# Reordering the four instruction queues around the block inverse of a gated delta rule layer

## The chip, the cores and the metric

One core of a Trainium2 chip runs the whole kernel. The metric is the device time in microseconds (us). The compute engines are TensorE (PE), VectorE (DVE), ScalarE (ACT) and GpSimd (POOL); SyncE (SP) issues every DMA of this kernel. Each engine works through its own list of instructions in order and waits on semaphores, so an instruction that waits holds up all that stand behind it on its engine.

## The reference, cut to what matters

```
# x: (16, 128, 256); 16 k/q heads, 32 v heads, head size 128
mixed = silu(conv4(x @ w_qkv)); q, k, v = split(mixed); z = x @ w_z
beta = sigmoid(x @ w_b); g = -exp(A_log) * softplus(x @ w_a + dt_bias)
q = l2norm(q) / sqrt(128); k = l2norm(k)
for t in range(128):                 # per batch and v head, S is 128x128
    S = S * exp(g[t])
    delta = (v[t] - k[t] @ S) * beta[t]
    S = S + outer(k[t], delta)
    o[t] = q[t] @ S
x = layernorm(x + (rmsnorm(o * silu(z)) * norm_w) @ w_out)
x = layernorm(x + cross_attention(x, ctx))
x = layernorm(x + moe(x))            # 7 experts, top 2, and a shared one
```

Only the first of the three parts, the recurrence, is touched by the change.

## The kernel before, in words

The recurrence over 128 positions is written as dense algebra: with L the strictly lower part of the decayed key products, delta is (I + L)^-1 applied to v. The inverse T of a 128x128 unit lower triangular matrix is built from its four 32x32 diagonal blocks, which VectorE inverts for 32 matrices at a time (the "solve"), and from products on TensorE that join 32-blocks to 64 and 64-blocks to 128.

Work runs in 64 steps n = 0..63, each a k/q head (n // 4) and a group of four batches (n % 4), and ten more steps that drain the pipeline. One step works on several stages at once:
- n: convolution taps of k and q (`kq_tap`, VectorE), their SiLU (L805, ScalarE), the key products (L1660, TensorE), decayed on VectorE (`products`, L1164). `store_x(n)` writes the diagonal blocks to DRAM.
- Once in four steps, `load_x(j)` brings 32 matrices' blocks back side by side into X; `inverse(j)` on VectorE starts in step n = 4(j+1). It is a generator of 40 pieces; `pump(room)` gives it room in ns at several places of a step, and each piece is charged the planner's cost (150 + 1.05 per element for a product, 180 + 1.72 for a sum). Where n % 4 == 3 a `pump(50000)` behind the last tap of v flushes what is left. It starts behind the norm transposes (`norms_tr`, TensorE) and `norm_sums` (L1211 and on, VectorE).
- Once in four steps (wn = n - 7 a multiple of 4, so n % 4 == 3) the inverse TI is stored (`store_t`, L338), its block-transposed copy TM is made on ScalarE (L854) and stored (`store_tn`, L344). `load_ta(wn)` (three loads, L353) and `load_tt(wn)` (four loads, L365) spread them for each step, into TA and TTF. `load_ta` of a new group waits until the tn store has landed.
- vn = n - 8: v projection (`v_proj`), taps (`v_tap`), SiLU (L861), transposes (L1682), and the first joining products: u1 from TA (L1607), negated and copied by ScalarE (L799), then t64 and tt64 from TTF (L1616, L1622), copied by ScalarE (L809, L813).
- m = n - 9: z projection (`z_proj`) and `z_silu`, the 128-blocks, `deltas` (L1564), their copies (L869), `outputs` (L1578), `gate` (L1185), `squares` (L730).
- k = n - 10: `og_sums` (L1461), their transposes, output projection, `y_head`, `y_add`.

The banks of PSUM tie the stages: `kq_proj(n+1)` writes banks 0 and 1, which VectorE reads until tap 3 of v; the v transposes write banks 4 and 5, which the delta copies read until then. `load_rows(n+3)` brings the decay rows (2 loads of 256 KB) that GpSimd works on two steps ahead. The order of the instructions on each engine is written out by hand in the loops over n.

Of the kernel before, what the change touches and what calls it, by code (L numbers as in the profile page):

```python
# [6 lines left out]
NSTEP = 4 * HK  # L7
LAG3, LAG4 = 9, 10
EARLY = 8
# [17 lines left out]
INV_OPS = 41  # L27
# [91 lines left out]
def decoder_layer(nc, x, ctx_kv, conv_w, w_qkv, w_z, w_b, w_a, w_out, dt_bias, a_log, norm_w,  # L119
# [5 lines left out]
    ACT = mybir.ActivationFunctionType  # L125
# [3 lines left out]
    with st:  # L129
# [146 lines left out]
        with nc.Block() as block:  # L276
            @block.sync
            def _(sp):
# [55 lines left out]
                def store_t(j):  # L334
                    sp.wait_ge(sem["inv"], INV_OPS * (j + 1))
                    if j >= 2:
                        sp.wait_ge(sem["ld_tt"], 256 * (j - 1))
                    sp.dma_start(tt_scr[j % 2].rearrange("c i s t -> (c i) (s t)"), at(TI, 0, full)).then_inc(sem["st_t"], 16)  # L338
# [69 lines left out]
                for n in range(NT):  # L408
# [12 lines left out]
                    if 0 <= wn < NSTEP and wn % 4 == 0:  # L421
                        store_t(wn // 4)
                        store_tn(wn // 4)
                        load_ta(wn)
                    if wn == 0:
                        load_tt(0)
                    if n < NSTEP:
                        store_x(n)
                    if n + 3 < NSTEP:
                        load_rows(n + 3)  # L430
                    if 0 < wn < NSTEP:
                        load_tt(wn)
                    if n < NSTEP and n % 4 == 3:
                        load_x(n // 4)
# [236 lines left out]
            def _(act):  # L671
# [109 lines left out]
                for n in range(NT):  # L781
# [12 lines left out]
                    if s3:  # L794
                        z_silu(m, 0)
# [5 lines left out]
                    if s3:  # L801
                        z_silu(m, 1)
# [8 lines left out]
                    if sv:  # L811
                        act.wait_ge(sem["t64"], vn + 1)
                        act.activation(at(TA, 0, [[64, 8], [1, 32]], 32, 32), ps(6, 256, [[1, 256]], 32, 32),  # L813
                                       ACT.Copy).then_inc(sem["t64_sb"], 1)
                    if s1 and sv and vn % 4 == 3:
                        split_hi("v", W_V, vn // 4 + 1)
# [35 lines left out]
                    if 0 <= wn < NSTEP and wn % 4 == 0:  # L852
                        act.wait_ge(sem["inv"], INV_OPS * (wn // 4 + 1))
                        act.activation(at(TM, 0, [[1, 32], [32, 32]]), at(TI, 0, [[32, 32], [1, 32]]), ACT.Copy).then_inc(sem["tn"], 1)  # L854
# [4 lines left out]
                    if sv:  # L859
                        act.wait_ge(sem["v_conv"], 6 * vn + 6)  # L860
                        act.activation(at(A2, 0, full), at(A2, 0, full), ACT.Silu).then_inc(sem["v_silu"], 1)  # L861
                    if s3:
                        if s4:
                            act.wait_ge(sem["og_mm"], k + 1)
                        if 0 <= k < NSTEP - 2:
                            act.wait_ge(sem["y_add"], k + 1)
                        for i in range(2):
                            act.wait_ge(sem["d_mm"], 2 * m + 1 + i)
                            act.activation(at(DL, i * 512, [[1, 512]]), ps(4 + i), ACT.Copy).then_inc(sem["delta"], 1)  # L869
# [74 lines left out]
            def _(dve):  # L944
# [277 lines left out]
                for n in range(NT):  # L1222
# [20 lines left out]
                    pump((1500 if n % 4 == 0 else 4300) if EARLY <= n < NSTEP else 0 if n == NSTEP else 5000 // rate)  # L1243
# [166 lines left out]
            def _(pe):  # L1410
# [173 lines left out]
                for n in range(NT):  # L1584
# [11 lines left out]
                    if s3:  # L1596
                        z_proj(m, 1)
                    if s4:
                        og_sums_tr(k)
# [10 lines left out]
                    if sv:  # L1610
                        v_proj(vn, 0)
# [13 lines left out]
                    if n % 4 == 0 and 4 <= n <= NSTEP:  # L1625
                        norms_tr(n // 4 - 1)
                    if sv:
                        v_proj(vn, 1)
# [197 lines left out]
```

## Time and profile before

| what | value |
|---|---|
| time, median of 3 runs | 2233.39 us (2230.86 to 2234.28) |
| the profiled execution's own time | 2234.28 us |
| its span, first to last instruction | 2232.4 us |
| mean granted TensorE clock | 0.965 |
| PE busy | 2020.2 us (90%) |
| DVE busy | 1787.1 us (80%) |
| ACT busy | 1458.0 us (65%) |
| POOL busy | 872.1 us (39%) |
| loop with all stages (158 to 1466 us of the span) | 1308 us, PE busy 1257.2, DVE busy 1178.4 |

The clock column of the profile is the share of 2.4 GHz that TensorE was granted; 0.5 is 1.2 GHz. The busy time of a matmul includes its passage through the array, so that matmuls back to back overlap in the rows. In the rows below a time in square brackets is idle time ahead of an instruction and who ended it; all times count from the span's start.

### The profile page before, as it was taken

The numbers are of one execution on the slowest core, as the hardware profiler recorded it, in microseconds if no ns is written. First come the engines' busy times: TensorE is split into PE (matmuls) and PEld (weight loads), VectorE is DVE, ScalarE is ACT, GpSimd is POOL, SyncE is SP. The second block draws the span as 40 slices with busy tenths as digits, with TensorE's granted clock in tenths as the row PEclk, the third lists the DMA queues.
The fourth block names the chain that finished last, engine by engine and source line by source line (L and its number), as shares of the span: only waits on it lengthen the run. The fifth ranks groups of instructions, "written<-read, shape, count | busy, mean of one in ns | idle before, by whom it ended". The sixth has DMA issues, their size and how long they took to land.

```text
span 2232.4 us, 48707 instructions
## 1 busy us (share of the span) xinstructions
PE 2020.2 (90%) x18444; PEld 1603.0 (72%) x18444; DVE 1787.1 (80%) x3136; ACT 1458.0 (65%) x2819; POOL 872.1 (39%) x586
## 2 busy tenths in 40 slices
PE   4648999999999999999999999998876899999998
PEld 3436787878888788887887888776764467666777
DVE  6789898998989989898898988976335777767765
ACT  4545766778777676776777777764766656565632
POOL 1623444354443544443444444421343123313232
PEclk8869999999999999999999999998999999999999
DMA  3422322333233323322233223121252021222232
GB/s 77 95 70 54 78 43 73 74 63 71 59 73 71 67 65 65 71 64 65 72 61 78 43 75 83 39 50 43 55 178 88 1 79 64 104 95 76 88 138 87
DMA packets 274629, 161.52 MB, mean 72 GB/s; under 512 B 209352, under 2 KB 246752, under 8 KB 269280
## 3 DMA queue, kind: packets, MB, share of 16 engines
q1 hardware_dynamic: 274400, 158.41, 27.5%
q8 instruction: 150, 2.46, 0.5%
q14 instruction: 79, 0.65, 0.1%
HBM read 122.43 MB, written 35.91 MB: 71 GB/s over the span
## 4 chain that ended last, share of the span: by engine, by line
PE 54%; DVE 26%; issue 7%; ACT 6%; DMA 3%; SPq 3%; POOL 2%; DVEq 0%; ACTq 0%; POOLq 0%
PE ps L1412 9%; PE ps L1414 7%; PE ps L1413 7%; DVE A L952 7%; PE ps L1798 4%; PE ps L1578 4%; PE ps L1543 4%; DVE BP L1164 3%; DVE TM L1012 3%; PE ps L1660 2%; PE ps L1682 2%; PE ps L1564 2%; ACT SC L899 2%; DVE UT L1000 2%; DVE TI L1016 2%
## 5 line engine op out<-in xcount | busy, mean ns | idle before, releaser
L952 DVE SCALAR_TENSOR_TENSOR A<-ps,CW,A 128x508 f32<-128x508 f32 (+2 forms) x768 | 515.1, 733 | 39.6 <-ACT A L705 37.2
L1412 PE MATMUL ps<-XH,WH 128*128 128x512 f32 x768 | 344.3, 448 | 70.4 <-DVE A L952 68.7
L523 POOL TENSOR_TENSOR EB<-EB,HJ 128x1024 f32<-128x1024 f32 x64 | 123.0, 1922 | 617.5 <-DMA EB<-decay_rows 617.5
L1413 PE MATMUL ps<-XL,WH 128*128 128x512 f32 x768 | 311.2, 405 | 0.0
L1414 PE MATMUL ps<-XH,WL 128*128 128x512 f32 x768 | 311.1, 405 | 0.0
L1543 PE MATMUL ps<-WO,SZ 128*128 128x256 f32 x1024 | 246.6, 386 | 17.5 <-ACT Q L718 9.3
L1412 PEld LDWEIGHTS ps<-XH,WH 128*128 128x128 f32 x768 | 150.7, 196 | 117.8 <-DVE A L952 61.8
L1543 PEld LDWEIGHTS ps<-WO,SZ 128*128 128x128 f32 x1024 | 195.0, 193 | 52.3 <-issue 16.3
L507 POOL TENSOR_TENSOR Y<-Y,DL 128x1024 f32<-128x1024 f32 x62 | 146.8, 2367 | 109.1 <-ACT DL L718 109.0
L899 ACT ACTIVATE SC<-ps,A 128x128 f32<-128x128 f32 x512 | 141.9, 384 | 59.1 <-DVE A L1317 58.4
L1414 PEld LDWEIGHTS ps<-XH,WL 128*128 128x128 f32 x768 | 150.1, 195 | 35.8
L1413 PEld LDWEIGHTS ps<-XL,WH 128*128 128x128 f32 x768 | 151.1, 197 | 21.0
L1164 DVE TENSOR_TENSOR BP<-ps,EB 128x512 f32<-128x512 f32 x256 | 158.4, 681 | 5.2 <-ACT EB L696 3.0
L579 POOL TENSOR_TENSOR SM<-SM 128x8 f32<-128x8 f32 x64 | 105.4, 1647 | 118.9 <-DVE SM L1192 118.8
L861 ACT ACTIVATE A<-A 128x1024 f32<-128x1024 f32 x64 | 67.8, 1060 | 124.7 <-DVE A L952 124.4
L1185 DVE TENSOR_TENSOR SZ<-SZ,ps 128x512 f32<-128x512 f32 x128 | 84.8, 684 | 76.4 <-PE ps L1578 76.4
L1660 PE MATMUL ps<-A 128*128 128x256 f32 x512 | 130.6, 398 | 11.8 <-DVE NQR L1201 10.8
L596 POOL TENSOR_TENSOR Q<-A 128x1024 f32<-128x1024 f32 x64 | 130.6, 2041 | 7.3 <-ACT A L805 6.9
L1178 DVE SCALAR_TENSOR_TENSOR Y<-ps,SM,Y 128x256 f32<-128x256 f32 x256 | 105.9, 475 | 33.7 <-POOL Y L507 25.3
L1578 PE MATMUL ps<-BP,DL 128*128 128x128 f32 x1024 | 127.2, 278 | 0.3 <-DVE Y L1178 0.3
L1564 PEld LDWEIGHTS ps<-VV,TTF 128*128 128x128 f32 x1024 | 124.3, 192 | 4.1 <-ACT TTF L838 0.8
L1564 PE MATMUL ps<-VV,TTF 128*128 128x128 f32 x1024 | 124.7, 275 | 0.7 <-ACT TTF L838 0.7
(217 smaller groups left out, 4740.7 us busy)
## 6 DMA issues: line engine op xcount, KB each, us to landing
EB<-decay_rows SPq DMA_DIRECT2D x128, 256.0 KB, 4.7
WE<-expert_halves SPq DMA_DIRECT2D x32, 1024.0 KB, 5.1
x_blocks<-BP SPq DMA_DIRECT2D x256, 32.0 KB, 1.6
X<-x_blocks SPq DMA_DIRECT2D x16, 512.0 KB, 5.0
tt_blocks<-TI SPq DMA_DIRECT2D x16, 512.0 KB, 2.6
tn_blocks<-TM SPq DMA_DIRECT2D x16, 512.0 KB, 2.6
TTF<-tt_blocks SPq DMA_DIRECT2D x256, 32.0 KB, 4.1
expert_halves<-BP SPq DMA_DIRECT2D x8, 1024.0 KB, 5.6
```

The costliest lines, as they stand in the source:

```text
L507: pool.tensor_tensor(yo, yo, at(y_buf(k), 0, full), ALU.add).then_inc(sem["y_add"], 1)
L596: pool.tensor_tensor(at(Q2, 0, full), at(buf, 0, full), at(buf, 0, full), ALU.mult).then_inc(sem["sq"], 1)
L899: t = act.activation(at(SC, i * 512 + h * 128, [[1, 128]]), ps(s_bank(a, i), h * 128, [[1, 128]]), ACT.Exp, bias=q(Q_MX + 4 * i + h, [[1, ...
L952: dve.scalar_tensor_tensor(acc, ps(i, 0, [[128, 4], [1, 128 - s]]), at(CW, tile * 4 + 3 - s, [[1, 1]]), acc, ALU.mult, ALU.add).then_inc(s ...
L1164: dve.tensor_tensor(slot(n, h * 1024 + v * 256, [[512, 2], [128, 2], [1, 128]]), ps(2 + h, 0, [[256, 2], [128, 2], [1, 128]]), at(EB, (n % ...
L1412: pe.matmul(out, sa, ma, start=(kt == 0), stop=False)
L1413: pe.matmul(out, sa, mb, start=False, stop=False)
L1414: return pe.matmul(out, sb_, ma, start=False, stop=(kt == 1))
L1543: t = pe.matmul(ps(o_bank(k, b, v), b % 2 * 256, [[1, 256]]), at(SZ, (k % 2) * 1024 + v * 512 + b * 128, [[1, 128]]), at(WO, v * 256, [[1, ...
L1564: t = pe.matmul(ps(4 + i, j * 128, [[1, 128]]), tt(m, pr * 128, [[1, 128]]), at(VV, pr * 128, [[1, 128]]), start=True, stop=True)
L1578: t = pe.matmul(ps(6 + i, (j % 2) * 256 + (j // 2) * 128, [[1, 128]]), at(DL, pr * 128, [[1, 128]]), slot(m, pr * 256 + 128, [[1, 128]]), ...
L1660: t = pe.matmul(ps(2 + b // 2, (b % 2) * 256, [[1, 256]]), at(buf, b * 128, [[1, 128]]), at(buf, b * 128, [[512, 2], [1, 128]]), start=Tru ...
```

## The change

The same instructions are issued on every engine, in another order on four of them, and the solve's pieces are dealt out otherwise.
- SyncE: in the steps with n % 4 == 3 from n = 11 on, `store_t`, `store_tn` and the `load_ta` behind them go behind `store_x(n)` and `load_rows(n + 3)`, and `load_x` goes ahead of `load_tt(wn)`.
- ScalarE: both `z_silu` go behind the copies of tt64 and t64 (one was ahead of the u1 copies, one behind them). The TM copy of the steps with n % 4 == 3 goes behind the v SiLU.
- VectorE: `pump` gives 3300 ns ahead of the taps of v in every step, where it gave 1500 in steps with n % 4 == 0 and 4300 in the others.
- TensorE: the u1 products go ahead of `z_proj(m, 1)` and `og_sums_tr(k)`; `v_proj(vn, 0)` goes behind the t64 and tt64 products and `norms_tr`.

```diff
--- before.py
+++ after.py
@@ -418,20 +418,23 @@
                         load_v(vn // 4 + 1)
                     if 0 <= wn < NSTEP and wn % 4:
                         load_ta(wn)
-                    if 0 <= wn < NSTEP and wn % 4 == 0:
-                        store_t(wn // 4)
-                        store_tn(wn // 4)
-                        load_ta(wn)
                     if wn == 0:
+                        store_t(0)
+                        store_tn(0)
+                        load_ta(0)
                         load_tt(0)
                     if n < NSTEP:
                         store_x(n)
                     if n + 3 < NSTEP:
                         load_rows(n + 3)
+                    if 0 < wn < NSTEP and wn % 4 == 0:
+                        store_t(wn // 4)
+                        store_tn(wn // 4)
+                        load_ta(wn)
+                    if n < NSTEP and n % 4 == 3:
+                        load_x(n // 4)
                     if 0 < wn < NSTEP:
                         load_tt(wn)
-                    if n < NSTEP and n % 4 == 3:
-                        load_x(n // 4)
                     if n == NSTEP + 2:
                         load_raw(0)
                         load_raw(1)
@@ -791,15 +794,11 @@
                         if k:
                             act.wait_ge(sem["og_tr"], k)
                         act.activation(at(RRW, 0, [[1, 128]]), ps(2, 0, [[1, 128]]), ACT.Copy).then_inc(sem["og_row"], 1)
-                    if s3:
-                        z_silu(m, 0)
                     if sv:
                         act.wait_ge(sem["u1"], vn + 1)
                         for i in range(2):
                             act.activation(at(U1, 0, [[1, 256]], 32 + 64 * i, 32), ps(6 + i, 0, [[1, 256]], 32 + 64 * i, 32), ACT.Copy,
                                            scale=-1.0).then_inc(sem["u1_sb"], 1)
-                    if s3:
-                        z_silu(m, 1)
                     if s1:
                         act.wait_ge(sem["kq_conv"], 6 * n + 6)
                         act.activation(at(kq_buf(n), 0, full), at(kq_buf(n), 0, full), ACT.Silu).then_inc(sem["kq_silu"], 1)
@@ -812,6 +811,10 @@
                         act.wait_ge(sem["t64"], vn + 1)
                         act.activation(at(TA, 0, [[64, 8], [1, 32]], 32, 32), ps(6, 256, [[1, 256]], 32, 32),
                                        ACT.Copy).then_inc(sem["t64_sb"], 1)
+                    if s3:
+                        z_silu(m, 0)
+                    if s3:
+                        z_silu(m, 1)
                     if s1 and sv and vn % 4 == 3:
                         split_hi("v", W_V, vn // 4 + 1)
                     if sv:
@@ -849,9 +852,6 @@
                         decay_exp(0)
                     if n < EARLY:
                         decay_exp(n + 1)
-                    if 0 <= wn < NSTEP and wn % 4 == 0:
-                        act.wait_ge(sem["inv"], INV_OPS * (wn // 4 + 1))
-                        act.activation(at(TM, 0, [[1, 32], [32, 32]]), at(TI, 0, [[32, 32], [1, 32]]), ACT.Copy).then_inc(sem["tn"], 1)
                     if EARLY <= n and n % 2 == 0 and n + 1 < NSTEP:
                         decay_exp(n + 1)
                         if n + 2 < NSTEP:
@@ -859,6 +859,9 @@
                     if sv:
                         act.wait_ge(sem["v_conv"], 6 * vn + 6)
                         act.activation(at(A2, 0, full), at(A2, 0, full), ACT.Silu).then_inc(sem["v_silu"], 1)
+                    if 0 <= wn < NSTEP and wn % 4 == 0:
+                        act.wait_ge(sem["inv"], INV_OPS * (wn // 4 + 1))
+                        act.activation(at(TM, 0, [[1, 32], [32, 32]]), at(TI, 0, [[32, 32], [1, 32]]), ACT.Copy).then_inc(sem["tn"], 1)
                     if s3:
                         if s4:
                             act.wait_ge(sem["og_mm"], k + 1)
@@ -1240,7 +1243,7 @@
                         norm_sums(n // 4 - 1)
                         if n >= EARLY:
                             under_way.append(inverse(n // 4 - 1))
-                    pump((1500 if n % 4 == 0 else 4300) if EARLY <= n < NSTEP else 0 if n == NSTEP else 5000 // rate)
+                    pump(3300 if EARLY <= n < NSTEP else 0 if n == NSTEP else 5000 // rate)
                     if sv:
                         v_tap(vn, 1)
                     if n == 4:
@@ -1593,10 +1596,6 @@
                         norms(n - 1)
                     if s4:
                         og_sums(k)
-                    if s3:
-                        z_proj(m, 1)
-                    if s4:
-                        og_sums_tr(k)
                     if sv:
                         pe.wait_ge(sem["ld_ta"], 48 * (vn + 1))
                         if m >= 1:
@@ -1607,8 +1606,10 @@
                                 t = pe.matmul(ps(6 + i, pr * 32, [[1, 32]], r0 + 32, 32), slot(vn, pr * 256 + r0 + 32, [[1, 32]], r0, 32),
                                               at(TA, pr * 64, [[1, 32]], r0, 32), start=True, stop=True)
                         t.then_inc(sem["u1"], 1)
-                    if sv:
-                        v_proj(vn, 0)
+                    if s3:
+                        z_proj(m, 1)
+                    if s4:
+                        og_sums_tr(k)
                     if sv:
                         pe.wait_ge(sem["ld_tt"], 64 * (vn + 1))
                         pe.wait_ge(sem["u1_sb"], 2 * vn + 2)
@@ -1624,6 +1625,8 @@
                         t.then_inc(sem["tt64"], 1)
                     if n % 4 == 0 and 4 <= n <= NSTEP:
                         norms_tr(n // 4 - 1)
+                    if sv:
+                        v_proj(vn, 0)
                     if sv:
                         v_proj(vn, 1)
                     if m == NSTEP - 1:
```

## Rows read from the trace of the kernel before

**Rows 1.** Windows by step, last sum for each kind 0, 1, 2, 3: engines busy, clock.

```profile
core 0: us, PE busy (x) PEld busy (x) DVE busy (x) ACT busy (x) POOL busy (x), PEclk, DMA share, GB/s
...
1012.65:1041.73 29.08, 25.37 (x248) 20.80 (x246) 25.23 (x50) 19.30 (x35) 14.23 (x9) 0.88 0.20 50
...
1111.18:1133.93 22.75, 22.75 (x248) 19.00 (x246) 20.38 (x50) 19.13 (x34) 15.82 (x10) 1.00 0.30 68
...
sum 329.64, PE 307.77 PEld 254.29 DVE 289.05 ACT 249.13 POOL 201.35; mean PE 23.67 PEld 19.56 DVE 22.23 ACT 19.16 POOL 15.49
...
sum 311.95, PE 297.08 PEld 247.20 DVE 310.17 ACT 184.05 POOL 120.23; mean PE 22.85 PEld 19.02 DVE 23.86 ACT 14.16 POOL 9.25
...
sum 295.63, PE 295.34 PEld 245.34 DVE 290.76 ACT 248.50 POOL 142.34; mean PE 22.72 PEld 18.87 DVE 22.37 ACT 19.12 POOL 10.95
...
sum 274.64, PE 273.72 PEld 226.29 DVE 206.72 ACT 201.14 POOL 91.80; mean PE 22.81 PEld 18.86 DVE 17.23 ACT 16.76 POOL 7.65
```

**Rows 2.** Timeline of TensorE: two waits, in steps 40 and 44.

```profile
919.04 0.59 PE L1616 MATMUL ps<-U,TTF 32*32 32x32 f32 x13 [1.42 <-DMA TTF<-tt_blocks]
...
1027.54 0.80 PE L1412 MATMUL ps<-XH,WH 128*128 128x512 f32 x1 [3.71 <-DVE A L952]
```

**Rows 3.** Timeline of TensorE, steps 47 and 48.

```profile
1102.32 1.04 PE L1682 MATMUL ps<-IDN,A 128*128 128x128 f32 x8
...
1104.89 0.48 PE L1412 MATMUL ps<-XH,WH 128*128 128x512 f32 x1
...
1107.45 0.50 PE L1412 MATMUL ps<-XH,WH 128*128 128x512 f32 x1
...
1109.15 0.69 PE L1607 MATMUL ps<-TA,BP 32*32 32x32 f32 x32
...
1111.42 0.59 PE L1616 MATMUL ps<-U,TTF 32*32 32x32 f32 x13
...
1122.18 0.48 PE L1412 MATMUL ps<-XH,WH 128*128 128x512 f32 x1
```

**Rows 4.** Timeline of ScalarE, step 47.

```profile
1095.77 2.03 ACT L854 ACTIVATE TM<-TI 128x1024 f32<-128x1024 f32 x1
...
1100.02 1.07 ACT L869 ACTIVATE DL<-ps 128x512 f32<-128x512 f32 x2
```

**Rows 5.** Timeline of the Sync queue, step 47: DMA issues.

```profile
1097.82 0.34 SPq L344 DMA_DIRECT2D tn_blocks<-TM  x1
...
1100.44 1.31 SPq L353 DMA_DIRECT2D TA<-tn_blocks  x3
...
1101.85 1.88 SPq L325 DMA_DIRECT2D x_blocks<-BP  x4
...
1104.79 1.86 SPq L365 DMA_DIRECT2D TTF<-tt_blocks  x4
```

**Rows 6.** Source L344: tn store, issue to landing, all 16.

```profile
DMA to landing us min/median/max: 2.6/2.6/2.8
```

**Rows 7.** Source L332: X load, issue to landing, all 16.

```profile
DMA to landing us min/median/max: 3.9/5.0/6.0
```

**Rows 8.** Source L365: TT loads, issue to landing, all 256.

```profile
DMA to landing us min/median/max: 1.7/4.1/6.3
```

**Rows 9.** Timeline of VectorE, step 48, and one row of step 52.

```profile
1112.81 0.17 DVE L1211 TENSOR_SCALAR SM<-ps 128x16 f32<-128x16 f32 x1 [2.71 <-PE ps L1453]
...
1115.64 2.69 DVE L952 SCALAR_TENSOR_TENSOR A<-ps,CW,A 128x508 f32<-128x508 f32 x4
...
1120.64 1.37 DVE L952 SCALAR_TENSOR_TENSOR A<-ps,CW,A 128x500 f32<-128x500 f32 x2
...
1121.93 0.73 DVE L996 TENSOR_TENSOR TM<-X,TI 128x64 f32<-128x64 f32 x3
...
1127.35 1.31 DVE L1185 TENSOR_TENSOR SZ<-SZ,ps 128x512 f32<-128x512 f32 x2
...
1206.56 3.11 DVE L996 TENSOR_TENSOR TM<-X,TI 128x32 f32<-128x32 f32 x2
```

**Rows 10.** Timeline of GpSimd, step 52.

```profile
1206.50 1.89 POOL L596 TENSOR_TENSOR Q<-A 128x1024 f32<-128x1024 f32 x1
```

## The prediction

> **What bounds the kernel now.** I read the page first (slices of the span, granted clock), then the windows cut at the step boundaries of the main loop, then the timelines of the engines over steps 47 and 48, then the landing times of the transfers that the change moves.
>
> The windows [rows 1] cut the loop at each start of ScalarE's q/k SiLU (L805). Steps come in fours. Kinds 2 and 3 (n%4) take 295.63 / 13 = 22.74 us and 274.64 / 12 = 22.89 us with TensorE busy throughout: TensorE's own floor. Kind 1 takes 311.95 / 13 = 24.00 us and there VectorE is busy 23.86 of it: VectorE sets the pace. Kind 0 takes 329.64 / 13 = 25.36 us on average, but spreads from 22.75 us at clock 1.00 to 29.08 us at clock 0.88. So a group of four steps takes 95.0 us against a floor of 91.0, and 13 such groups (n from 12) offer at most 52 us to a change of order.
>
> Why kind 0 spreads: there TensorE stands before `kq_proj(n+1)` until VectorE has finished tap 3 of v, 3.71 us in step 44, and the wait is followed by matmuls that take 0.80 us where they took 0.48 to 0.50; in step 40 it waited 1.42 us for the TTF load ahead of the 32-row products [rows 2, 3]. The granted clock of the long steps is that of a stretch at 1.2 GHz inside one at 2.4 GHz.
>
> **The change part by part.** Nothing is computed less. Orders change on four queues, and VectorE's share of the block inverse ("solve") moves between steps. I lay the new order over step 47 to 50 of the trace. P is the start of `z_proj(m, 0)`, 1104.89 in step 48; `kq_proj(49)` starts at P + 17.29 and the next step at P + 22.75 [rows 1, 3].
>
> *ScalarE, TN copy (once in 4 steps).* The 2.03 us copy now sits in a gap ahead of the v SiLU, which VectorE ends at about 1099.05. Behind the SiLU (1.05 us) it runs 1100.1 to 1102.1, and the two delta copies end at 1103.2, not 1101.1 [rows 4]. TensorE's v transposes, which want the second of them by about 1102.8 (they start at 1102.32), start their second half some 0.5 us later [rows 3]. **+0.5 us per group**; VectorE, idle then, can't hide it as it waits for those products. P of step 48 becomes 1105.4.
>
> *Sync queue (same step).* Now: tn store at 1097.82, its landing 2.6 us later frees the TA loads at 1100.44, then x stores, decay rows, TT loads from 1104.79, X load [rows 5, 6]. New: x stores and rows first (2.9 us of issue, 1101.85 to 1104.79 now; out by about 1101 then), tt store, then the tn store waits for the copy: 1102.2. Queued behind that wait are the TA loads, the X load and the four TT loads. The tn store moved its 512 KB alone in 2.6 us; now the 512 KB of decay rows and the tt store are ahead of it. Bounds: 2.6 us, and the 5.0 us that the X load, of the same size, takes behind rows and TT loads [rows 6, 7]. Between them I take 3.9: landed at 1106.1. The TA loads take 1.3 us to issue and land last at some 2.75 us: 1108.85. The X load follows, TT loads are issued from 1108.2, the last 1.4 us later, and a TT load lands in 1.7 to 6.3 us, median 4.1 [rows 5, 8]. With the median: **TTF is complete at 1113.7**; step 48 uses it at 1111.42 now [rows 3].
>
> *The skill against this order.* The Trainium skill (DMA: Bandwidth & Descriptors, "Queues, rings and completion order") says that each DMA engine takes the descriptors of one ring in order. By that the tn store can't pass the rows at all, which lies with the upper bound (5.0) and would add 1.1 us to the lateness, 14 us over 13 groups, 2274 in place of 2260. No row before shows a store behind decay rows.
>
> *TensorE.* The 32-row u1 products go ahead of `z_proj(m, 1)` and the first `v_proj` goes behind the 32-row TT products and the norm transposes. The work is the same. u1 is wanted at P + 2.56 (where `z_proj(m, 1)` starts, 1107.45) instead of P + 4.26, so at 1107.95: TA lands 0.9 us after it. The TT products were at P + 6.53, behind u1, `v_proj` and a ScalarE copy; now `z_proj` (1.5 us) and the row transpose fill that: 2.4 us behind u1, at 1111.25 [rows 3]. TTF is 2.45 us late. In time the norm transposes would come 1.5 us earlier, which is what VectorE sits 2.71 us for in kind 0; with 0.9 + 2.45 = 3.35 us of waiting they come later: VectorE's L1211, 1.39 us behind the first TT product, at 1115.1 instead of 1112.81 [rows 3, 9].
>
> *VectorE.* `pump` now gives 3300 in every step. By the code's planner costs, kind 0 gets 3321 instead of 1615 before the v taps (six more pieces: four L996, one L1000, one L1012), and 4588 instead of 3666 behind tap 3. Three L996 planned at 651 took 0.73 us, so I price the 1706 and 922 of the plan a little higher: +1.75 and +0.95 us. Kind 1 loses 688 + 1942 ahead of its taps, 2.6 us: more than its lag of 24.00 - 22.74 = 1.26 us, so that wait goes. Kinds 2 and 3 change by -1.0 and +1.0 there, hidden by TensorE's floor. In kind 0: 1115.1, plus 2.83 us to the v taps as in step 48, plus 1.75, plus contention. The two L996 products of step 52 took 3.11 us against 0.24 each, while GpSimd squared Q (1.89 us) [rows 9, 10]: up to 2.6 us; none in step 48. I take 1.3. v taps at 1121.0, first half of tap 3 done 5.7 us later (1115.64 to 1121.3 in step 48), `kq_proj` at 1126.8. TensorE itself would be there at 1105.4 + 17.29 + 3.35 = 1126.0: the two chains nearly meet, so a drop of the clock (29.08 - 22.75 - 3.71 = 2.6 us in step 44) mostly hides in VectorE's lag or in the wait that follows.
>
> The Trainium skill (GPSIMD Engine Reference, "1. Specifications") says GpSimd shares its SBUF interface with VectorE, contending with VectorE operations of two SBUF inputs; the 3.11 us row agrees. The six new pieces are five such products and a reduction.
>
> *The next step.* VectorE's gates started 6.7 us behind the start of tap 3 (1120.64 to 1127.35) [rows 9] and now 7.65. With the taps setting `kq_proj`, `kq_proj` starting 0.8 us into tap 3, gates (1.3 us) and the squares (0.65 us) end 8.8 us behind `kq_proj`; `og_sums` wants them 5.45 + 2.0 us behind it. So +1.3 us there, a new wait.
>
> **Sum for kinds 0 and 1:** 1126.8 + 5.45 + 22.74 + 1.3 - 1105.4 = 50.9 us, against 25.36 + 24.00 = 49.4: +1.5. With +0.5: +2.0 us per group, x 13 = +26 us. The first solve step, n = 8, waits for its X load anyway and takes the planner's extra 1.7 whole: +1.7. The unchanged prologue, tail and attention/expert parts add nothing; z SiLUs moved behind the T copies are still 1 us ahead of their reader. Total +27 us. The profiled execution ran 2234.3 us (span 2232.4), 0.9 above the median: 2234.3 + 27 = 2261, against the median 2260.
>
> **Bounds.** Both transfers at their low ends (2.6; 1.7) have TTF ready by 1110, before it is wanted. Then L1211 is at 1111.75, `kq_proj` at 1122.1 plus contention against TensorE's 1122.7. Without contention kinds 0 and 1 take 46.2 us (-35 us in all); with 2.6 us of it, 48.8 us: -0.6 + 0.5, nothing. At the high ends (5.0; 6.3) TTF is 3.3 us later still: +70 us.
>
> **Rivals.** *Faster:* the stores are not slowed and TTF lands before 1111; kind 0 gains the 1.5 us of earlier norm transposes, kind 1 loses its wait. With half the contention, 47.5 us for the two kinds: -1.4 per group, -17 us, 2216. For it: TT loads that landed in 1.7 us; against: all behind rows took about 4. It decides where TTF is there before TensorE wants it. *It cancels:* transfers in time, but the six early pieces meet GpSimd: 2233, give or take 8. *Worse:* transfers near their high ends, over 2284.
>
> **Chances.** Late transfers at my price 0.62 (2243 to 2284); cancelled 0.13; faster 0.13; worse 0.12. A measurement of this kernel tells about 0.2%, 4.5 us, from no change: faster 0.18, same 0.08, slower 0.74. The range from 2222 to 2284 leaves out the worse case and half of the faster one.
>
> **What would show it.** Kind 0 steps of some 27 us with TensorE waiting for TA or TTF loads ahead of L1616; kind 1 at about 23.9 with its wait moved from `kq_proj` to `og_sums`; kind 3 longer by 0.5 with the transposes waiting for the delta copies; the tn store landing in over 3 us. Wrong if the TA and TTF waits are absent, or if kind 0 is near 23 us.

## The result, and the profile after

The changed kernel takes 2295.56 us (median of 4 runs, 2291.90 to 2298.26), against 2232.97 us of the kernel before on the same chip: ratio 1.0281, 95% interval 1.0261 to 1.0300. It is slower by 62.6 us. The prediction said slower, by 27 us, 2260 us, with a range from 2222 to 2284. The direction came, the size did not: the time lies 12 us above the range. The profiled execution's span is 2297.4 us, 65.0 above that of before.

The windows of the kernel after, cut as in [rows 1] at the starts of the q/k SiLU (here L804; lines below the diff's hunks have moved by up to 3). One row is step 48, the sums are those of kinds 0, 1, 2 and 3.

```profile
1155.68:1183.23 27.55, 26.35 (x261) 21.65 (x260) 22.39 (x50) 19.43 (x33) 13.02 (x7) 0.88 0.28 61
...
sum 376.20, PE 346.54 PEld 283.77 DVE 315.06 ACT 252.11 POOL 169.28; mean PE 26.66 PEld 21.83 DVE 24.24 ACT 19.39 POOL 13.02
...
sum 289.11, PE 289.11 PEld 245.32 DVE 270.96 ACT 185.65 POOL 123.17; mean PE 22.24 PEld 18.87 DVE 20.84 ACT 14.28 POOL 9.47
...
sum 290.49, PE 290.49 PEld 246.76 DVE 265.03 ACT 250.36 POOL 134.22; mean PE 22.35 PEld 18.98 DVE 20.39 ACT 19.26 POOL 10.32
...
sum 316.31, PE 265.95 PEld 222.67 DVE 229.41 ACT 197.23 POOL 133.43; mean PE 22.16 PEld 18.56 DVE 19.12 ACT 16.44 POOL 11.12
```

Read them against [rows 1], with 13, 13, 13 and 12 windows. Kind 0 went from 25.36 to 28.94 us, at a granted clock of 0.87 to 0.92 in 12 of the 13 windows, kind 1 from 24.00 to 22.24, kind 2 from 22.74 to 22.35, kind 3 from 22.89 to 26.36. Most of kind 3's increase belongs to the step behind it: the new wait for TA lies just ahead of the SiLU at which the windows are cut, so it is counted there. The rest, 0.6 us, is the v transposes that wait for the delta copies. The group of four is what compares: 94.99 before, 99.89 now. The +4.9 us times 13 is 64 us, the whole loss.

What TensorE waited for in these 13 groups (who waited for whom: total, times, longest), in the kernel before and in the kernel after:

```profile
PE ps L1412 <- DVE A L952: 30.7, 21, 3.7
PE ps L1616 <- DMA TTF<-tt_blocks: 4.3, 5, 1.4
```

```profile
PE ps L1606 <- DMA TA<-tn_blocks: 45.2, 13, 4.7
PE ps L1415 <- DVE A L955: 17.5, 5, 3.7
PE ps L1685 <- ACT DL L872: 10.6, 13, 3.2
PE ps L1464 <- ACT DL L733: 9.2, 9, 1.2
PE ps L1617 <- DMA TTF<-tt_blocks: 3.0, 4, 0.9
```

L1412 and L1415, where they wait for VectorE, are `kq_proj`, L1606 the u1 products, L1685 the v transposes, L1464 `og_sums` and L1617 the TT products. Before there was hardly any wait for TA. Now it is there in every group, 3.5 us on average. The longest wait of L1685, 3.2 us, lies behind the last group; the other twelve sum to 7.4.

Its cause, in step 47: the Sync queue, and ScalarE.

```profile
1142.58 0.92 SPq L374 DMA_DIRECT2D EB<-decay_rows  x2
1143.60 0.38 SPq L338 DMA_DIRECT2D tt_blocks<-TI  x1
1145.13 0.32 SPq L344 DMA_DIRECT2D tn_blocks<-TM  x1
1150.87 1.94 SPq L353 DMA_DIRECT2D TA<-tn_blocks  x3
...
1153.39 1.85 SPq L365 DMA_DIRECT2D TTF<-tt_blocks  x4
...
1143.00 2.10 ACT L864 ACTIVATE TM<-TI 128x1024 f32<-128x1024 f32 x1
...
1144.90 1.10 ACT L872 ACTIVATE DL<-ps 128x512 f32<-128x512 f32 x2
```

The tn store follows the copy, at 1145.13, and its landing lets the TA loads go at 1150.87: 5.7 us, where it was 2.6. Over the kernel (issue to landing of the tn store, the tt store and the TT loads):

```profile
DMA to landing us min/median/max: 2.6/5.6/7.6
...
DMA to landing us min/median/max: 2.6/5.8/6.8
...
DMA to landing us min/median/max: 1.6/3.6/6.3
```

TensorE at the same place:

```profile
1145.67 1.07 PE L1685 MATMUL ps<-IDN,A 128*128 128x128 f32 x8 [0.55 <-ACT DL L872]
...
1148.28 0.48 PE L1415 MATMUL ps<-XH,WH 128*128 128x512 f32 x1
...
1154.14 0.69 PE L1606 MATMUL ps<-TA,BP 32*32 32x32 f32 x32 [3.21 <-DMA TA<-tn_blocks]
...
1157.92 0.90 PE L1617 MATMUL ps<-U,TTF 32*32 32x32 f32 x13 [0.86 <-DMA TTF<-tt_blocks]
...
1160.29 0.63 PE L1416 MATMUL ps<-XL,WH 128*128 128x512 f32 x1
...
1162.74 0.40 PE L1416 MATMUL ps<-XL,WH 128*128 128x512 f32 x1
...
1172.06 0.47 PE L1415 MATMUL ps<-XH,WH 128*128 128x512 f32 x1
```

There are two losses behind each other. First TensorE stands, 3.21 + 0.86 us. Then the same matmul takes 0.63 where it takes 0.40 later: TensorE runs at the lower of its two clock levels for a while. P, the start of `z_proj(m, 0)`, is 1148.28, and `kq_proj` starts at P + 23.8, against P + 17.3 in [rows 3]. Of the 6.5 us, 4.1 are the two waits, and the other 2.4 the slow stretch. The stretch costs a little more than that, up to 2.7, as the new order needs only 17.0 us for the same way where it waits for nothing (step 50).

### The profile page after: what moved, and what is told of

Same layout as the page of the kernel before. It is cut to its first block, busy times and chain, and to the rows that moved or that the text cites. A ratio compares the mean times of both kernels' runs of the same rounds, so it can differ in the third digit from the quotient of the medians.

```text
span 2297.4 us, 48707 instructions
## 1 busy us (share of the span) xinstructions
PE 2038.4 (89%) x18444; PEld 1631.3 (71%) x18444; DVE 1771.5 (77%) x3136; ACT 1460.3 (64%) x2819; POOL 879.3 (38%) x586
## 4 chain that ended last, share of the span: by engine, by line
PE 56%; DVE 22%; issue 6%; DMA 6%; ACT 6%; SPq 2%; POOL 1%; DVEq 0%; ACTq 0%; POOLq 0%
PE ps L1415 8%; PE ps L1417 7%; PE ps L1416 7%; DVE A L955 6%; PE ps L1546 6%; PE ps L1801 4%; PE ps L1581 4%; DMA tn_blocks<-TM 4%; PE ps L1663 3%; PE ps L1567 3%; DVE BP L1167 2%; DVE TI L1044 2%; PE ps L1685 2%; PE ps L1551 2%; ACT SC L902 1%
## 5 line engine op out<-in xcount | busy, mean ns | idle before, releaser
L1415 PE MATMUL ps<-XH,WH 128*128 128x512 f32 x768 | 346.5, 451 | 56.6 <-DVE A L955 55.0
L1417 PE MATMUL ps<-XH,WL 128*128 128x512 f32 x768 | 319.3, 416 | 0.0
L1416 PE MATMUL ps<-XL,WH 128*128 128x512 f32 x768 | 318.2, 414 | 0.0
L1415 PEld LDWEIGHTS ps<-XH,WH 128*128 128x128 f32 x768 | 155.9, 203 | 91.9 <-DVE A L955 45.1
L582 POOL TENSOR_TENSOR SM<-SM 128x8 f32<-128x8 f32 x64 | 116.3, 1817 | 244.9 <-DVE SM L1195 244.9
L510 POOL TENSOR_TENSOR Y<-Y,DL 128x1024 f32<-128x1024 f32 x62 | 146.2, 2358 | 97.7 <-ACT DL L721 97.7
L1417 PEld LDWEIGHTS ps<-XH,WL 128*128 128x128 f32 x768 | 155.0, 202 | 37.6
L1416 PEld LDWEIGHTS ps<-XL,WH 128*128 128x128 f32 x768 | 156.4, 204 | 25.5
```

Source lines behind the costliest of these rows:

```text
L510: pool.tensor_tensor(yo, yo, at(y_buf(k), 0, full), ALU.add).then_inc(sem["y_add"], 1)
L1415: pe.matmul(out, sa, ma, start=(kt == 0), stop=False)
L1416: pe.matmul(out, sa, mb, start=False, stop=False)
L1417: return pe.matmul(out, sb_, ma, start=False, stop=(kt == 1))
```

## Experiments

A group's length in the table is the sum of the mean windows of the four kinds. "Waits" is all of TensorE's waits in them, per group. "Floor" is four steps without a wait at full clock, from kind 2 of kernels where it waits for nothing: 4 x 22.59 = 90.4 with TensorE's order of before, 4 x 22.35 = 89.4 with the new one. "Rest" is what is left. It is mostly the low clock; up to 0.5 us of it, with the order of before, is that steps of kinds 0 and 3 are somewhat longer even without a wait (22.75 us in step 48 of before, 22.90 in kind 3 of e6). The runs come from several chips, so the ratio, to the kernel before on the same chip, is what compares; 1% is 22 us.

| kernel | us | ratio (95%) | group | waits | rest |
|---|---|---|---|---|---|
| before | 2232.97 | 1 | 94.99 | 2.8 | 1.8 |
| after | 2295.56 | 1.0281 (1.0261, 1.0300) | 99.89 | 6.5 | 4.0 |
| e1 Sync order alone | 2262.22 | 1.0122 (1.0097, 1.0147) | 97.03 | 4.3 | 2.3 |
| e6 pump alone | 2290.53 | 1.0257 (1.0218, 1.0296) | 98.96 | 5.8 | 2.8 |
| e13 copy alone | 2299.84 | 1.0328 (1.0295, 1.0361) | 99.69 | 5.8 | 3.5 |
| e5 TensorE and z alone | 2222.32 | 0.9943 (0.9922, 0.9963) | 94.14 | 2.9 | 1.8 |
| e14 Sync order and pump | 2308.64 | 1.0369 (1.0333, 1.0404) | 100.22 | 6.2 | 3.6 |
| e2 after, Sync order undone | 2322.74 | 1.0384 (1.0364, 1.0404) | 102.05 | 8.4 | 4.3 |
| e3 after, rows behind X load | 2288.05 | 1.0245 (1.0205, 1.0284) | 99.14 | 6.1 | 3.7 |
| e4 after, copy undone | 2303.63 | 1.0313 (1.0291, 1.0335) | 99.93 | 6.4 | 4.1 |
| e7 after, pump undone | 2283.32 | 1.0210 (1.0162, 1.0258) | 98.77 | 5.2 | 4.2 |
| e8 after, Sync order and copy undone | 2260.90 | 1.0118 (1.0078, 1.0158) | 97.17 | 5.1 | 2.7 |
| e10 pump alone, Y addition cut | 2249.14 | 1.0086 (1.0055, 1.0118) | 96.85 | 3.8 | 2.7 |
| e11 before, Y addition cut | 2212.40 | 0.9922 (0.9895, 0.9950) | 93.89 | 2.3 | 1.2 |
| e15 after, Y addition cut | 2285.10 | 1.0258 (1.0226, 1.0290) | 99.36 | 5.6 | 4.4 |
| e9 e5, TT loads ahead of rows | 2221.35 | 0.9960 (0.9938, 0.9982) | 93.82 | 3.1 | 1.4 |
| e12 e9, solve dealt anew | 2248.55 | 1.0081 (1.0057, 1.0105) | 95.82 | 4.0 | 2.4 |
| e16 e5, solve dealt anew | 2228.26 | 0.9995 (0.9975, 1.0016) | 94.60 | 3.1 | 2.1 |

Two theories stood against each other once the traces were compared. *Late blocks:* the tn store is issued behind the late copy and lands slowly behind the decay rows, and what queues behind it is late. *Solve pieces:* VectorE's six additional pieces in kind 0 meet GpSimd's work, and that sets `kq_proj`.

**The Sync order: e1, e2, e3.** e1 is the kernel before with this one hunk of the change; e2 is the kernel after without it; e3 is the kernel after with the rows of that step behind the X load.

```
 e1, against before               e3, against after
 x stores                         x stores
 decay rows                       tt store, tn store, TA loads
+tt store, tn store, TA loads     X load
+X load                          +decay rows (n % 4 == 3)
 TT loads                         TT loads
```

> The kernel before with the new order of the Sync queue alone. Theory A (the tn store behind decay rows and tt store lands late, so TA and TTF reach TensorE late): the tn store lands in 5.6 us instead of 2.6, TA loads are issued some 5 us later than before, kind 0 steps show waits of 1 to 4 us for TA or TTF, total +25 to +55 us over the kernel before. Theory B (the length of kind 0 comes from the solve pieces moved into it and from the order on TensorE, the DMA being late only as a by-product): within 10 us of the kernel before.

> The changed kernel with the Sync queue's order of before. Theory A: the tn store, issued behind the late copy but with no rows ahead of it, lands in 2.6 us again; TA loads at about 2 us before they are wanted; at least 40 of the 63 us come back, 2235 to 2255 us. Theory B: 2280 us or more, kind 0 steps still 28 us or longer.

> The changed kernel with only the decay rows of the steps with n % 4 == 3 moved behind the X load (x stores, tt store, tn store, TA loads, X load, rows, TT loads). Theory A says that the rows ahead of the stores are what slows them: the tn store lands in about 3 us, TA waits shrink from 3.3 to below 1 us, TT loads wait behind rows and come later, total 2255 to 2280 us. If instead it is the position behind the late TM copy that costs, the tn store still lands more than 5 us after its issue or the TA waits stay at 3 us, total about 2295 us.

TensorE's waits in e1:

```profile
PE ps L1610 <- DMA TA<-tn_blocks: 24.1, 12, 3.0
...
PE ps L1619 <- DMA TTF<-tt_blocks: 12.2, 11, 1.7
```

The order alone costs 27 us, as the theory of late blocks had it: the tn store is issued 3.3 us later than before, counted from the v SiLU, lands after 6.7 us in the median, and TA is late by 2.0 us a group. But undoing the order in the kernel after, e2, makes things worse, by 23 us (27 by the medians), where the same theory had expected at least 40 us back. The tn store lands in 2.6 again, but now x stores, rows and TT loads all queue behind the late copy. TensorE's waits in e2:

```profile
PE ps L1614 <- DMA TTF<-tt_blocks: 67.1, 13, 6.2
PE ps L1412 <- DVE A L952: 27.0, 11, 3.5
```

e3 names what slows the store. With x stores and the tt store still ahead of it but the rows behind, the tn store lands in 2.6 us (2.6 to 3.3), and the tt store in 2.7 instead of 5.8. It is the rows. Yet only 7.5 us come back, fewer than the 15 to 40 that were expected, and the intervals of e3 and of the kernel after overlap: the wait goes to the TTF loads, which now stand behind the rows (40.1 us in 13 waits). Of the three orders tried with the late copy none is free: TA and TTF together cost 3.7 us a group in the kernel after, 5.4 in e2 and 3.1 in e3.

**The copy: e13, e4.** The kernel before with the copy behind the v SiLU; the kernel after with it ahead.

```
+v SiLU (waits for v_conv)
 TM copy; the tn store waits for it
-v SiLU (waits for v_conv)
```

> The kernel before with the TM copy alone moved behind the v SiLU; the Sync order stays as before, so the tn store, which waits for the copy, holds the x stores, the decay rows and the TT loads behind it. The theory that the solve pieces of kind 0 are the largest part expects little here: the +0.5 us per group that I priced (the v transposes wait for the delta copies), 7 us, plus some of the TTF waits that the kernel after with the Sync order of before showed: 2240 to 2255 us. The theory that the lateness of the blocks is what costs expects much more, since here TTF is later than in any other order: above 2265 us.

> The changed kernel with the TM copy ahead of the v SiLU again. Theory A: the tn store's issue is then bound by x stores and rows, some 1 us earlier than now, and it still lands in 5 to 6 us, so the TA wait falls by about 1 us only; kind 3 steps lose their 0.5 us wait for the delta copies; total 2275 to 2285 us. Theory A' (the copy is what makes TA late): TA waits below 1 us and 2245 us or less.

e13 took 2299.84 us, 45 us more than the theory of the solve pieces allowed, and what that of late blocks expected: 73 us above before by the ratio, 67 by the medians. A copy of 2 us, moved past one activation, costs by itself as much as the whole change: that activation waits for VectorE (3.18 us in step 47), and the copy now waits with it. TensorE's waits, the Sync queue of step 47, and two windows (steps 48 and 56):

```profile
PE ps L1616 <- DMA TTF<-tt_blocks: 51.7, 13, 5.4
PE ps L1412 <- DVE A L952: 18.3, 17, 1.3
PE ps L1682 <- ACT DL L869: 2.9, 12, 0.5
```

```profile
1143.92 0.34 SPq L344 DMA_DIRECT2D tn_blocks<-TM  x1
...
1149.87 1.77 SPq L374 DMA_DIRECT2D EB<-decay_rows  x2
1151.74 1.86 SPq L365 DMA_DIRECT2D TTF<-tt_blocks  x4
```

```profile
1153.39:1180.05 26.66, 23.20 (x248) 19.02 (x246) 21.67 (x50) 19.05 (x35) 16.08 (x10) 1.00 0.42 85
...
1350.79:1380.48 29.69, 25.43 (x248) 20.80 (x246) 22.55 (x50) 19.32 (x34) 16.11 (x10) 0.89 0.34 80
```

The tn store goes out at 1143.92, 13.9 us behind the start of its step's window (1130.07). In [rows 5] it is 9.5 us behind (1097.82, in the window that starts at 1088.30). What is queued behind it leaves these 4.3 us later, down to the TT loads, and TTF is 4.0 us late in every group. The +0.5 us for the v transposes is there too (12 waits, at most 0.5), and is nothing beside it. The two windows price the clock: in step 48 TensorE waited 2.61 us for TTF and 0.61 for VectorE and the clock stayed at 1.00; in step 56 it waited 3.98 and the clock fell. 26.66 - 3.22 = 23.44 and 29.69 - 3.98 = 25.71: the fall costs 2.3 us.

e4, the copy early in the kernel after, gains nothing; neither of the two expectations (2275 to 2285, or below 2245) came. The tn store leaves 1.1 us earlier and takes 6.6 us to land in the median instead of 5.6, and TA waits as long (45.1 us in 12). Counted from the start of the v SiLU, the TA loads, which wait for that landing, leave after 1.4 us in the kernel before and after 9.2 (after), 9.2 (e1) and 9.0 (e4), means of 12 groups, whether the copy is early or late. So with the new order of the queue the landing depends on the rows and stores ahead of the store and not on the copy; the place of the copy costs only where the order is the old one (e13, e2).

**The solve pieces: e6, e7, e14.**

```
-pump((1500 if n % 4 == 0 else 4300) if EARLY <= n < NSTEP else ...)
+pump(3300 if EARLY <= n < NSTEP else ...)
```

> The kernel before with the new dealing of the solve (3300 in every step) alone. By my terms kind 0 gets 1.75 us of VectorE work ahead of the v taps and 0.95 behind, kind 1 loses its wait of 1.3 us. Theory A: kinds 0 and 1 together change by +1 to +2 us (0 to +25 us in all). Theory B: kind 0 grows by 3 us or more, +30 us or more in all.

> The changed kernel with the dealing of the solve of before (1500 and 4300). Theory A: the TA wait stays at 3 to 4 us and most of the loss with it, 2275 to 2290 us. Theory B: kind 0 falls by 3 us or more, kind 1 rises by 1, 2265 us or less.

> The kernel before with the new Sync order and pump 3300. Alone, the one cost 27 us and the other 54. If both add up: some 2315 us. If a late start of kind 0 (TensorE waits 1 to 3 us for TA) moves VectorE's solve pieces past GpSimd's three operations, contention falls where waiting grows, and the two together cost less than their sum: 2285 to 2300 us, with the stretch from the start of VectorE's L1211 to the v taps below the 9.2 us that it took with the pump alone.

e6's waits, and VectorE and GpSimd in step 48:

```profile
PE ps L1412 <- DVE A L952: 69.9, 13, 5.7
```

```profile
1151.23 5.36 DVE L996 TENSOR_TENSOR TM<-X,TI 128x64 f32<-128x64 f32 x4
...
1150.78 1.91 POOL L596 TENSOR_TENSOR Q<-A 128x1024 f32<-128x1024 f32 x1
1152.66 1.26 POOL L492 TENSOR_TENSOR WL<-WR,WH 128x512 fp32r<-128x512 f32 x1
1153.89 2.35 POOL L507 TENSOR_TENSOR Y<-Y,DL 128x1024 f32<-128x1024 f32 x1
```

Alone, the pieces cost 57 us. In step 48 four products that take 1.00 us while GpSimd does nothing (below, the kernel after) take 5.36, and end only when the third of GpSimd's three operations in a row has ended (1156.24). Which instructions are stretched differs from group to group (the four take 1.0 to 5.5 us), but from the start of L1211 to the v taps it is 9.2 us on average, where the kernel before takes 4.8, and `kq_proj` waits 5.4 us per group. Undone in the kernel after, they give back only 16 us (12 by the medians; the interval of e7 is wide). e14 shows that two of the large costs nearly add up when TensorE's order is the old one: 27 + 57 = 84, measured 82 by the ratio, 76 by the medians. I had expected 2285 to 2300 us there, from a shorter stretch between L1211 and the v taps. It took 2308.64, although the stretch did fall, to 7.4 us: what it gave back, the waits for TA and TTF took.

**GpSimd's share: e10, e11, e15.** The addition of Y on GpSimd is cut from 1024 to 4 elements, which leaves out the rest of that sum; the time is of interest alone.

```
-pool.tensor_tensor(yo, yo, at(y_buf(k), 0, full), ALU.add)
+pool.tensor_tensor(yn, yn, at(y_buf(k), 0, [[1, 4]]), ALU.add)
```

> The kernel before with the new dealing of the solve alone, and GpSimd's addition of Y (y_add, 2.36 us on 1024 elements a partition) cut to 4 elements; what it leaves out is the rest of that sum. Theory C (solve products of VectorE stand still while GpSimd works on SBUF, and the six pieces moved ahead of the v taps fall into GpSimd's squares, z split and Y addition): the four L996 products of kind 0, which took 5.4 us behind all three, take about 3 us, kind 0 falls from 30.9 to 26 to 28.5 us, total 2235 to 2260 us. Rival (VectorE's own extra work and the clock, not GpSimd): kind 0 stays above 30 us, total within 8 us of 2290.

> The kernel before with the same cut of the Y addition, to tell what the cut gives by itself: theory C expects the long kind 0 steps of 29 us to vanish, 10 to 30 us in all; the rival expects less than 5 us.

> The kernel after with GpSimd's addition of Y cut to 4 elements (leaves out the rest of that sum). If contention with GpSimd is a large part in the kernel after as it was with the pump alone (41 us came back there, 21 in the kernel before), 25 to 40 us come back: 2255 to 2270 us. If in the kernel after the late blocks alone set the end of kind 0, VectorE's stall lies behind TensorE's wait only partly and under 15 us come back: above 2280 us.

In the kernel with the pump alone it gives back 38 us (1.0257 to 1.0086), in the kernel before 17 (0.9922), in the kernel after 5 by the ratios (1.0281 to 1.0258) or 10 by the medians. e10 came as theory C expected in total, and the stretch from L1211 (here L1212) to the v taps fell from 9.2 to 7.2 us. e15's waits:

```profile
PE ps L1607 <- DMA TA<-tn_blocks: 40.7, 12, 4.2
...
PE ps L1416 <- DVE A L956: 5.0, 3, 1.8
```

The waits for VectorE fell from 17.5 to 5.0 us, and the time moved by 5 to 10 us only, as the waits for TA stayed and the clock was low with them. In the kernel after, what this addition costs beside VectorE is small; the contention with GpSimd's other operations was not taken away in any run.

**TensorE's order, and late blocks as a whole: e5, e8.** e5 is the kernel before with the new order of TensorE and the z SiLUs; e8 is the kernel after with Sync order and copy of before, so e5 plus pump.

```
 norms(n - 1); og_sums(k)
+u1 products (TA)
 z_proj(m, 1); og_sums_tr(k)
-u1 products (TA)
-v_proj(vn, 0)
 TT products; norms_tr
+v_proj(vn, 0)
 v_proj(vn, 1)
```

> The kernel before with the new order on TensorE and of the z SiLUs alone. Theory A: TTF, which lands some 0.3 us after kind 0 wants it now, is wanted 1.5 us earlier, so TTF waits of 1 to 2 us in kind 0; VectorE gets its norm sums hardly earlier; total within 10 us of the kernel before. Rival: the norm transposes come 1.5 us earlier and the kernel gains 10 to 25 us.

> The changed kernel with both the Sync queue's order and the place of the TM copy of before; order on TensorE, z SiLUs and the dealing of the solve stay new. Theory A (late blocks: TA or TTF behind a late or slow store is what lengthens kind 0, whichever of the two it hits): no TA wait, TTF waits below 1.5 us, at least 45 of the 63 us come back, 2230 to 2250 us. Theory B (solve pieces in kind 0 by themselves): 2265 us or more.

e5 takes 2222.32 us: this part of the change is a gain, of 13 us by the ratio. By the table nearly all of it is TensorE's own work packing closer: 22.59 to 22.35 us a step, times 52 steps is 12.5 us. That is the size the rival had, but not by its mechanism: the norm sums reach VectorE 0.3 us earlier on average, not 1.5, as waits for TTF came (19.2 us in 13, where before had 4.3). e8 takes 2260.90, between the two ranges that were expected, so neither theory alone holds. By the ratios, e5 with the pump (e8) costs 39 us above e5, e5 with the late blocks (e7) 60, and with both (the kernel after) 75. Seen from the kernel after, undoing the late blocks (Sync order and copy together) gives back 36 us, undoing the pump 16, and undoing both 75: each hides part of the other, and the late blocks are the larger part. The theory of the solve pieces, which e6 had made the stronger one, is the smaller part in the kernel after, and not nothing.

**A version that beats both: e9, e12, e16.** All build on e5.

```
 e9: load_tt(wn) ahead of load_rows(n + 3) in steps of kind 3
 e12: e9, pump((1500, 4300, 4300, 7000)[n % 4]) ahead of the v taps,
      pump((2900, 1000, 3600, 2900)[n % 4]) at the step's end
 e16: e5, pump((1500, 3300, 4300, 6000)[n % 4]) ahead of the v taps
```

> The kernel before with the new order on TensorE and of the z SiLUs, and in the steps with n % 4 == 3 the TT loads issued ahead of the decay rows. If what is left in that version's kind 0 (24.9 us on average) is the TTF load behind the rows, the TTF waits of 0.4 to 2.4 us go, and later rows move GpSimd's work behind the solve pieces: kind 0 near 23 us, 2190 to 2210 us. Rival: the rows are then late for GpSimd and rr for ScalarE, and nothing is gained, 2220 us or more.

> The version with TT loads ahead of the rows, and 1.9 us of the solve moved out of kind 1, where VectorE sets the pace, into kind 3, where it idles 3.7 us, with nothing added to kind 0 (room 1500, 4300, 4300, 7000 ahead of the taps, 2900, 1000, 3600, 2900 at the end). Kind 1 falls from 24.1 to 22.6 to 23 us, kind 3 rises by 0.5 us at most: 10 to 18 us below the version without it. Rival: kind 3 then waits for VectorE at the q/k projection by 1 us or more and eats the gain.

> The kernel before with TensorE's and z's new order and the solve dealt 1500, 3300, 4300, 6000 to the steps of kinds 0 to 3: kind 0 gets what it has before, kind 1 gives 1942 of its pieces ahead of the v taps away, kind 3 takes 957 more. If VectorE sets the pace of kind 1 (24.1 us against TensorE's 22.6), 0.7 to 1.5 us per group come off the 2222 us of the same kernel without the new dealing: 2203 to 2213 us, with kind 3 at 22.7 to 23.1 us. If the pieces are stalled by GpSimd wherever they run, nothing is gained: 2220 us or above.

The waits of e9 and of e16:

```profile
PE ps L1545 <- ACT TTF L840: 21.6, 13, 3.3
ACT DL L720 <- POOL SM L581: 32.9, 13, 4.1
```

```profile
PE ps L1461 <- ACT DL L730: 19.9, 29, 1.3
PE ps L1412 <- DVE A L952: 16.4, 18, 1.8
```

e9 takes e5's waits for TTF away (19.2 us) and gets 21.6 us for a ScalarE copy. ScalarE is late there because it waits for GpSimd's L581 (32.9 us in 13 waits), and this stands behind GpSimd's work on the decay rows, which now come later: the rival of the expectation came. The time is that of e5 within its interval. e16 was made to shorten kind 1, and this did not come: kind 1 takes 23.89 us as in e5. Kind 0 fell from 25.12 to 23.72, and kinds 2 and 3 rose from 22.80 and 22.33 to 23.16 and 23.83, with waits at `og_sums` and `kq_proj`. By the ratio it loses 12 us against e5. e12, expected 10 to 18 us below e9, is 27 above it: kind 1 stays at 23.88 and kinds 2 and 3 pay. e5 and e9 are the fastest that compute everything, 0.9943 and 0.9960 of before; both intervals lie below 1. No run that computes everything has a group below 93.8 us.

## Why the prediction had the direction and not the size

The main mechanism was right: blocks that land late make TensorE wait. What failed is the price of the clock: I let it hide, and the kernel after has 4.0 us of rest in a group, mostly the low clock. Step 48 of after against the steps of the prediction, in us behind P:

| | predicted | measured |
|---|---|---|
| tn store issued | -3.2 | -3.15 |
| tn store landed | 0.7 | 2.6 |
| u1 products wanted / TA complete | 2.55 / 3.45 | 2.65 / 5.9 |
| TTF complete | 8.3 | 9.6 |
| first reciprocal-norm operation (L1211, now L1214) | 9.7 | 11.8 |
| v taps | 15.6 | 17.0 |
| `kq_proj` | 21.4 | 23.8 |

- **v transposes +0.5 us per group: right.** 0.55 us in step 47, 7.4 us in 12 of the 13 groups, 0.6 each.
- **The Sync queue's order and issue times: right; the landing of the tn store: mis-sized.** I took 3.9 us between 2.6 and 5.0. It was 5.6 in the median, above my upper bound. That bound came from the X load [rows 7], which had rows and TT loads ahead of it; no row of before had a store there. The TA loads behind the store took 3.3 us to the last landing in step 47 instead of 2.75. I also tied the landing to the issue, and so to the copy; e4 shows that the copy's place did not matter there. The Trainium skill's rule that I had quoted (DMA: Bandwidth & Descriptors, "Queues, rings and completion order": descriptors of a ring are taken in order) speaks for the longer landing, and e3 agrees: without the rows ahead, 2.6 us.
- **Waiting for blocks 0.9 + 2.45 = 3.35 us: the sum nearly right, its parts not.** Measured 45.2 / 13 + 3.0 / 13 = 3.5 + 0.2 = 3.7. That the sums agree is luck. The slow store makes TA late instead of TTF, and the TT products, wanted later by then, wait little. A consequence that I did not follow: with u1 ahead of `z_proj(m, 1)` and `og_sums_tr`, the wait for TA holds these too, and with them VectorE (next fence).
- **Contention 1.3 us: too small.** The four L999 take 1.00 us in step 48 and 3.08 in step 16; over the 13 steps they take 28.1 us, 2.16 per step, so 1.2 above 1.00. But other pieces are stretched too. From L1214 to the v taps I had 2.83 + 1.75 + 1.3 = 5.9 us. It is 7.0 on average, 5.2 to 8.9. The 2.83 came from step 48 of before, one of its shortest; the average there was 4.8. e6 shows what the bound of 2.6 missed: 4.4 us on four products, when three GpSimd operations run back to back. Behind late blocks more of the pieces fall into GpSimd's gap (7.0 us here, 7.4 in e14, 9.2 in e6).
- **"A drop of the clock mostly hides": the step that failed.** I had 95.0 + 2.0 = 97.0 us for a group. That is 91 us of TensorE and 6 us of waits (0.5 + 0.9 + 2.45 + 0.8 at `kq_proj` + 1.3), and nothing for the clock. Measured is 99.9: the floor at 89.4, waits of 6.5, and 4.0 us of rest. Against my sum the floor is 1.6 us lower, the waits 0.5 higher, and the rest 4.0 higher: 2.9 us, times 13 is 38, and I was short by 35.6. I argued that VectorE would be behind TensorE anyway, so that slow matmuls ran in its shadow. In 8 of 13 groups it was not: `kq_proj` waits for nothing there, and TensorE's delay counts in full, the slow stretch included. In the other five, where the pieces took 7.8 to 8.9 us, it waits 2.6 to 3.8 us. e13 prices a slow stretch at 2.3 us. Before, with waits of over 3 us in 3 of 13 groups, the rest was 1.8.
- **The wait of kind 1 goes, and one comes at `og_sums`: right.** Kind 1 takes 22.24 us, and L1464 waits 9.2 us in 9 groups, 1.0 each against my 1.3 in all 13. The wait falls ahead of the cut of the windows, so kind 0 has it.
- **The rival that ended nearest is "worse: transfers near their high ends".** It had a chance of 0.12, and its price rested on transfers alone. The tn store was beyond the end, the TT loads (3.6 us in the median) below the middle.

VectorE of the kernel after in step 48, and the products of step 16:

```profile
1157.10 0.17 DVE L1195 SCALAR_TENSOR_TENSOR SM<-ps,SM 128x8 f32<-128x8 f32 x1 [3.68 <-PE ps L1472]
1160.10 0.17 DVE L1214 TENSOR_SCALAR SM<-ps 128x16 f32<-128x16 f32 x1 [2.84 <-PE ps L1456]
...
1163.02 1.00 DVE L999 TENSOR_TENSOR TM<-X,TI 128x64 f32<-128x64 f32 x4
...
366.96 3.08 DVE L999 TENSOR_TENSOR TM<-X,TI 128x64 f32<-128x64 f32 x4
```

GpSimd at the same two places:

```profile
365.13 1.27 POOL L495 TENSOR_TENSOR WL<-WR,WH 128x512 fp32r<-128x512 f32 x1 [0.74 <-ACT WH L683]
...
367.36 2.35 POOL L510 TENSOR_TENSOR Y<-Y,DL 128x1024 f32<-128x1024 f32 x1 [0.96 <-ACT DL L721]
...
1164.00 1.27 POOL L495 TENSOR_TENSOR WL<-WR,WH 128x512 fp32r<-128x512 f32 x1 [3.14 <-ACT WH L683]
```

In step 48 GpSimd idles from 1160.9 to 1164.00 and the products run at full speed; in step 16 the last of them ends only after L510 has run.

What stays open: why in steps 36 and 60 of e13 waits of 3.85 and 4.02 us came with a clock of 0.94, where 3.27 us gave 0.88 in step 28. The effects of the parts are not additive where blocks are late (by the ratios the four parts alone: 27 + 57 + 73 - 13 = 144, the whole 63), and the runs show which pairs hide each other, not a rule for it. In the kernel after, either the new order of the queue or the late copy undone alone gains nothing (e2, e4), and both undone give back 36 us (e8).

## What to carry to other kernels

Ask of a moved copy first which DMA waits for it and what stands behind that DMA in its queue: here a 2 us copy moved past one activation held a whole queue back by 4.3 us, and none of the three orders of the queue that were tried with it brought them back. Price a TensorE wait of several microseconds with the slow stretch that follows it, and count this as hidden only where another engine is shown to be later in that very step. And a part that gains may be wrapped in parts that lose: of four edits here one gained 13 us and three lost 27, 57 and 73 by themselves.

## What the runs showed of the hardware

- A 512 KB store that lands in 2.6 us by itself took 5.6 in the median, up to 7.6, behind two 256 KB loads of decay rows, and 2.6 again with these moved behind it (e3), other stores still ahead in the queue.
- Four VectorE products of two SBUF inputs, 1.00 us when GpSimd idles, took 5.36 us while three GpSimd operations ran without a gap (e6, step 48). The Trainium skill (GPSIMD Engine Reference, "1. Specifications") names a shared SBUF interface; this row agrees.
- After a wait of 3.98 us TensorE's clock fell from 2.4 to 1.2 GHz for a stretch that cost 2.3 us (e13, step 56, granted clock 0.89); after 2.61 us it stayed (step 48, 1.00). In the kernel after it stayed at 1.00 in the group with a wait of 2.34 us for TA (step 32).
